# Attention and mixture of experts in one kernel: the second stage's matmuls with plain f32 operands

## The chip, the core and the metric

The kernel runs on one core of a Trainium2 chip. The metric is the device time of one execution in microseconds. Three executions of the kernel before took 203.18, 204.4 and 205.56 us; their median is 204.4.

## The reference

The input x has 32 sequences of 64 tokens, each 256 wide, 2048 tokens in all. Two blocks follow one another, each adding to x.

The first is cross attention: x is normalised per token, projected to queries; a context of 64 tokens per sequence gives keys and values; 16 heads of 16; scores are clipped, masked and put through a softmax; the result goes through Wo, is scaled, normalised again and added.

The second is a mixture of experts on the normalised result:

```python
logits = x @ gate_w.T                       # 8 experts
rw, sel = top_k(softmax(logits), 2); rw = rw / rw.sum()
down = einsum('td,ebd->teb', x, wd) + bd    # 8 experts x 64
h = gelu(down) * combine[:, :, None]
expert_out = einsum('teb,edb->td', h, wu) + combine @ bu
shared = gelu(x @ ws_d.T + bs_d) @ ws_u.T + bs_u
```

All inputs and outputs are f32.

## The kernel before

The program is written by hand for each engine: PE (matmuls), ACT, DVE and POOL (elementwise work), and SP (transfers). Each engine runs its own list in order and waits for semaphores of the others; there is no planner. Weights and x stay in on-chip memory.

**First stage.** Tokens go in 8 chunks of 256 (`NCH`, `CH`). For chunk c, the function `attend` of each engine runs scores, exponentials, capping, weighing with values, denominators, the division (`divide`, L788 and L790), while it already computes queries, keys and values of chunk c + 1 and normalises chunk c + 2. Projections use pairs of rounded operands: a tensor w is split into hi (rounded to f32r, a reduced f32) and lo = w - hi, and a product is three matmuls, hi hi, hi lo, lo hi. The first chunk uses plain f32 operands in some of its matmuls.

**Second stage.** Tokens go in 4 groups of 512 (`NG`, `GR`), function `mix` of each engine. PE transposes normalised tokens (L433) into a bank; ACT takes them as `h2t_hi` (L680) and DVE forms `h2t_lo` (L907). PE multiplies with the down weights, 4 blocks m of 128 outputs, each over 2 blocks k of the contraction (`down`, with `matmul3`), and with shared and gate weights (`shared_and_gates`), 512 columns at a time. ACT applies gelu into `g_sb` (L700). DVE chooses the two experts (`choose`, `combine`); PE spreads the routing weights over rows (`broadcast_combine`); DVE multiplies them in (`weigh_experts`, L964). ACT rounds the result to `gc_hi` (L705), DVE (m = 0, 1, 3) and POOL (m = 2) form `gc_lo` (L970, L1201). PE's `up` then computes output tiles of 128 tokens x 256 columns: first a plain f32 matmul with shared weights and biases (`w5_sb`), then three rounded matmuls for each m. The first call of `up` in a group makes two tiles at once and waits for each m; two more calls make the other two tiles. DVE adds the result to y (L958) and SP stores it.

**The weights of the second stage** are loaded by SP early. During chunk 0, DVE waits for them and rounds the three large ones (`round_weights`, L845), then casts the selector and the identity; POOL forms their lo parts (`weights_rest`, L1175) between its coefficients for chunk 2 and the lo part of that chunk's h (`rest_of_ht`, L1166), which PE's queries of chunk 2 wait for, along with ACT's copy of the values (L629). DVE goes on to split Wo and Wq (L857, L860). All PE matmuls but transposes carry the helper's line L269.

Of the kernel before, what the change touches and what calls it, by code (L numbers as in the profile page):

```python
# [8 lines left out]
NE, BOT = 8, 64  # L9
# [16 lines left out]
POOL_M = 2  # L26
# [13 lines left out]
def xattn_moe(nc, x, ctx_t, mask_t, wq, wk, wv, wo, bo, gamma, beta, rscale, vecs,  # L40
# [6 lines left out]
    with es:  # L47
# [3 lines left out]
        def sem(name):  # L51
            return es.enter_context(nc.semaphore(name))
# [13 lines left out]
        wdn_hi, wdn_lo = sb("wdn_hi", [P, KT, NE * BOT], f32r), sb("wdn_lo", [P, KT, NE * BOT], f32r)  # L66
        wsg_hi, wsg_lo = sb("wsg_hi", [P, KT, SG], f32r), sb("wsg_lo", [P, KT, SG], f32r)
        wup_sb = sb("wup_sb", [P, PM, H])
        wup_hi, wup_lo = sb("wup_hi", [P, PM, H], f32r), sb("wup_lo", [P, PM, H], f32r)
# [50 lines left out]
        h2t_hi, h2t_lo = sb("h2t_hi", [P, 2, KT, GR], f32r), sb("h2t_lo", [P, 2, KT, GR], f32r)  # L120
        g_sb = sb("g_sb", [P, PM, GR])
        gc_hi, gc_lo = sb("gc_hi", [P, PM, GR], f32r), sb("gc_lo", [P, PM, GR], f32r)
# [35 lines left out]
        ffn_rest, wq_split = sem("ffn_rest"), sem("wq_split")  # L158
# [22 lines left out]
        h2t_hi_ready, cr_ready, split_ready = sem("h2t_hi_ready"), sem("cr_ready"), sem("split_ready")  # L181
# [12 lines left out]
        gc_hi_ready, gc_lo_ready, gc_lo2_ready = sem("gc_hi_ready"), sem("gc_lo_ready"), sem("gc_lo2_ready")  # L194
# [72 lines left out]
        def _(pe):  # L267
# [169 lines left out]
            def matmul3(o, w_hi, w_lo, rows, slot):  # L437

                for k in range(KT):
                    matmul(o, w_hi[:, k, rows], h2t_hi[:, slot, k, :], k == 0, False)  # L440
                    matmul(o, w_hi[:, k, rows], h2t_lo[:, slot, k, :], False, False)
                    done = matmul(o, w_lo[:, k, rows], h2t_hi[:, slot, k, :], False, k == KT - 1)
                return done

            def shared_and_gates(g):
                pe.wait_ge(h2t_ready, 2 * g + 2)
                matmul3(b_sg[0:SG, :], wsg_hi, wsg_lo, slice(0, SG), g % 2).then_inc(sg_psum, 1)
# [16 lines left out]
            def down(g, m):  # L464

                if m >= 2:
                    pe.wait_ge(g_ready, PM * g + m - 1)
                matmul3(b_d[m % 2][:, :], wdn_hi, wdn_lo, slice(m * P, (m + 1) * P),
                        g % 2).then_inc(d_psum, 1)
# [104 lines left out]
            pe.wait_ge(split_ready, 3)  # L574
            pe.wait_ge(ffn_rest, 3)
# [8 lines left out]
        def _(act):  # L584
# [118 lines left out]
            def round_weighed(g, m):  # L703
                act.wait_ge(gc_ready, PM * g + m + 1)
                nc.scalar.activation(gc_hi[:, m, :], g_sb[:, m, :], ACT.Copy).then_inc(gc_hi_ready, 1)  # L705

            def mix(g):
                nxt = g < NG - 1
                gelu(g, 0)
                gelu(g, 1)  # L710
                if nxt:
                    take_h2t(2 * g + 2)
                if g == 0:
                    normalise2(3)
                    gelu(g, 2)
                    gelu(g, 3)
                    take_h2t(3)
                    take_combine(g)
                else:
                    take_combine(g)  # L720
                    if nxt:
                        take_h2t(2 * g + 3)
                    gelu(g, 2)
                    round_weighed(g, 0)
                    gelu(g, 3)
                    round_weighed(g, 1)
                for m in range(2 if g else 0, PM):
                    round_weighed(g, m)
# [36 lines left out]
        def _(dve):  # L765
# [103 lines left out]
            def attend(c, prev, after, last=False):  # L869
# [10 lines left out]
                if last:  # L880
                    split_h2t(0)
# [4 lines left out]
                if last:  # L886
                    take_delta(c - 1)
                    split_h2t(1)
# [13 lines left out]

            def split_h2t(c):

                dve.wait_ge(h2t_hi_ready, c + 1)
                part = (slice(0, P), c // 2 % 2, slice(0, KT), slice(c % 2 * CH, (c % 2 + 1) * CH))
                V.tensor_tensor(h2t_lo[part], b_t2[:, :].rearrange("p (k t) -> p k t", k=KT),  # L907
                                h2t_hi[part].bitcast(f32), ALU.subtract).then_inc(h2t_ready, 1)
# [58 lines left out]
            def rest_of_weighed(g, m):  # L967

                dve.wait_ge(gc_hi_ready, PM * g + m + 1)
                V.tensor_tensor(gc_lo[:, m, :], g_sb[:, m, :], gc_hi[:, m, :].bitcast(f32),  # L970
                                ALU.subtract).then_inc(gc_lo_ready, 1)

            def mix(g):
                nxt, after = g < NG - 1, g < NG - 2
                if g == 0:
                    split_h2t(2)
                    combine(0)
                    split_h2t(3)
# [3 lines left out]
                else:  # L982
                    if nxt:
                        split_h2t(2 * g + 2)
                    weigh_experts(g, 0)
                    if nxt:
                        split_h2t(2 * g + 3)
                weigh_experts(g, 1)
                weigh_experts(g, 2)
                if g:  # L990
                    rest_of_weighed(g, 0)
                weigh_experts(g, 3)
                if not g:
                    rest_of_weighed(g, 0)
                rest_of_weighed(g, 1)
                rest_of_weighed(g, 3)
# [86 lines left out]
        def _(pool):  # L1083
# [86 lines left out]
            def weights_rest():  # L1170

                pool.wait_ge(split_ready, 3)
                for n, (hi, lo, w) in enumerate(((wdn_hi, wdn_lo, wdn_sb), (wsg_hi, wsg_lo, wsg_sb),
                                                 (wup_hi, wup_lo, wup_sb))):
                    G.tensor_tensor(lo[:, :, :], w[:, :, :], hi[:, :, :].bitcast(f32),  # L1175
                                    ALU.subtract).then_inc(ffn_rest, 1)
                    pool.wait_ge(ffn_rest, n + 1)

            def attend(c, prev, after, nxt=True):
# [9 lines left out]
                if not prev:  # L1189
                    weights_rest()  # L1190
# [6 lines left out]

            def rest_of_weighed(g):

                pool.wait_ge(gc_hi_ready, PM * g + POOL_M + 1)  # L1200
                G.tensor_tensor(gc_lo[:, POOL_M, :], g_sb[:, POOL_M, :], gc_hi[:, POOL_M, :].bitcast(f32),  # L1201
                                ALU.subtract).then_inc(gc_lo2_ready, 1)
                pool.wait_ge(gc_lo2_ready, g + 1)
# [38 lines left out]
            rest_of_weighed(0)  # L1242
# [6 lines left out]
            rest_of_weighed(1)  # L1249
# [5 lines left out]
            rest_of_weighed(2)  # L1255
            exp_difference(3)
            pool.wait_ge(e2_ready, 4)
            rest_of_weighed(NG - 1)
# [59 lines left out]
```

## Time and profile before

| | |
|---|---|
| median of 3 executions | 204.4 us |
| profiled execution, its own time | 205.37 us |
| its span, first to last instruction | 203.6 us |
| mean granted clock of PE | 0.975 of full |
| busy: PE, DVE, ACT, POOL | 172.3, 150.1, 121.1, 96.3 us |

The profiled execution spends 1.77 us outside its span and lies 0.97 us above the median. The span falls into a start and the first stage up to about 127 us, and the four groups of the second stage after it, the last of which ends near 200 us, followed by the last addition and store. Busy time of PE overlaps between neighbouring matmuls, so throughput is read from starts, not from durations.

### The profile page before, as it was taken

What the parts mean: (1) busy time and instruction counts of PE and PEld (TensorE: products, weight loads), DVE (VectorE), ACT (ScalarE), POOL (GpSimd) and SP (SyncE); (2) the same over time, 40 slices, a digit from 0 to 9 for tenths busy, and PEclk for the clock granted to TensorE, in tenths of its full rate; (3) what the DMA queues carried; (4) which work ended last, traced back from release to release, by engine and by line L of the source; (5) the groups of instructions that cost most, each with busy time, mean ns of one, the idle gap of its engine ahead of it and who ended that gap; (6) DMA issues with size and microseconds to landing.
All of it is one profiled execution on the core that took longest, in us unless ns stands there. A gap on an engine that the chain in (4) does not pass through costs nothing. (4 is left out here: it accounts for less than half of the span.)

```text
span 203.6 us, 4688 instructions
## 1 busy us (share of the span) xinstructions
PE 172.3 (85%) x1716; PEld 140.3 (69%) x1716; DVE 150.1 (74%) x364; ACT 121.1 (59%) x264; POOL 96.3 (47%) x150
## 2 busy tenths in 40 slices
PE   0797467699897979789787887989899999999993
PEld 0576366598786969578676664866885896698692
DVE  1368199838678688899899897998997884855552
ACT  2246519377959599586799445856258446722710
POOL 2310089763574775758754804935198460210020
PEclk9999969679999999999999999999999999999999
DMA  6989120010010100102000000000030003003003
GB/s 204 223 215 372 54 53 0 3 53 5 0 55 0 52 0 0 52 0 50 5 3 0 5 0 5 0 0 0 3 103 0 2 5 103 0 0 103 0 3 103
DMA packets 7616, 9.33 MB, mean 46 GB/s; under 512 B 957, under 2 KB 5782, under 8 KB 7598
## 3 DMA queue, kind: packets, MB, share of 16 engines
q1 hardware_dynamic: 7166, 8.56, 14.0%
q10 hardware_dynamic: 432, 0.53, 0.9%
q8 instruction: 11, 0.18, 0.4%
q14 instruction: 7, 0.06, 0.1%
HBM read 6.99 MB, written 2.10 MB: 45 GB/s over the span
## 5 line engine op out<-in xcount | busy, mean ns | idle before, releaser
L788 DVE RECIPROCAL rden<-bank 128x512 f32<-128x512 f32 x8 | 26.8, 3354 | 3.6 <-PE bank L269 3.6
L782 DVE TENSOR_SCALAR p_sb<-e_sb,e_cap 128x512 f32<-128x512 f32 x32 | 15.9, 504 | 11.2 <-ACT e_sb L636 11.2
L269 PE MATMUL bank_s<-qbd,kt_sb 64*128 64x128 f32 x256 | 19.5, 294 | 0.7 <-issue 0.7
L588 ACT ACTIVATE h_sb<-x_sb,nmr,rstd 128x256 f32<-128x256 f32 (+1 forms) x16 | 8.7, 594 | 18.1 <-POOL nmr L1098 18.1
L636 ACT ACTIVATE e_sb<-bank_s 128x512 f32<-128x512 f32 x32 | 17.4, 603 | 2.1 <-PE bank_s L269 2.0
L269 PEld LDWEIGHTS bank_s<-qbd,kt_sb 64*128 64x128 f32 x256 | 16.4, 196 | 2.7 <-issue 1.3
L269 PE MATMUL bank<-wup_hi,gc_hi 128*128 128x256 f32 x64 | 18.2, 320 | 0.0
L629 ACT ACTIVATE vbd<-bank 64x128 f32<-64x128 f32 x64 | 13.9, 266 | 6.7 <-PE bank L269 6.4
L700 ACT ACTIVATE g_sb<-bank_s,vec_sb 128x512 f32<-128x512 f32 x16 | 11.0, 687 | 11.5 <-PE bank_s L269 11.5
L603 ACT ACTIVATE qbd<-bank,bq_place,const_sb 128x256 f32<-128x256 f32 x30 | 14.5, 563 | 5.1 <-PE bank L269 5.1
L269 PE MATMUL bank<-p_sb,vbd 128*32 128x64 f32 x512 | 12.0, 229 | 5.6 <-DVE p_sb L782 5.6
L1152 POOL TENSOR_TENSOR ctx_lo<-ctx_sb,ctx_hi 128x512 fp32r<-128x512 f32 x7 | 9.2, 1314 | 15.5 <-DVE ctx_hi L867 14.7
L269 PE MATMUL bank<-wup_lo,gc_hi 128*128 128x256 f32 x64 | 15.6, 279 | 0.0
L1201 POOL TENSOR_TENSOR gc_lo<-g_sb,gc_hi 128x512 fp32r<-128x512 f32 x4 | 5.4, 1339 | 20.9 <-ACT gc_hi L705 20.9
L269 PEld LDWEIGHTS bank<-p_sb,vbd 128*32 128x32 f32 x512 | 8.5, 113 | 9.6 <-DVE p_sb L782 6.8
L617 ACT ACTIVATE kt_sb<-bank,bk_par,const_sb 128x256 f32<-128x256 f32 x28 | 13.4, 557 | 1.1 <-PE bank L269 1.1
L674 ACT ACTIVATE h_sb<-y_sb,nmr,rstd 128x256 f32<-128x256 f32 x16 | 8.6, 601 | 9.0 <-POOL nmr L1145 8.9
L269 PE MATMUL bank<-ht_hi,wq_hi 128*128 128x256 f32 x24 | 8.0, 332 | 7.0 <-ACT vbd L629 4.8
L1159 POOL TENSOR_TENSOR ctxn_lo<-ctxn,ctxn_hi 128x512 fp32r<-128x512 f32 x6 | 8.6, 1427 | 11.1 <-ACT ctxn_hi L641 11.1
L269 PE MATMUL bank_s<-h2t_hi,wdn_hi 128*128 128x512 f32 x32 | 13.4, 420 | 0.0
L269 PE MATMUL bank_s<-h2t_hi,wdn_lo 128*128 128x512 f32 x32 | 12.6, 395 | 0.0
L269 PEld LDWEIGHTS bank<-wup_hi,gc_hi 128*128 128x128 f32 x64 | 12.1, 188 | 0.8 <-ACT gc_hi L705 0.2
(160 smaller groups left out, 531.1 us busy)
## 6 DMA issues: line engine op xcount, KB each, us to landing
ctx_sb<-in_ctx_t SPq DMA_DIRECT2D x8, 256.0 KB, 2.6
out_y<-y_sb SPq DMA_DIRECT2D x8, 256.0 KB, 2.1
x_sb<-in_x SPq DMA_DIRECT2D x1, 1024.0 KB, 11.7
x_sb<-in_x SPq DMA_DIRECT2D x2, 256.0 KB, 4.4
x_sb<-in_x SPq DMA_DIRECT2D x1, 512.0 KB, 9.1
wdn_sb<-in_wdn SPq DMA_DIRECT2D x1, 512.0 KB
wup_sb<-in_wup SPq DMA_DIRECT2D x1, 512.0 KB
wk_sb<-in_wk ACTq DMA_DIRECT2D x1, 256.0 KB, 3.1
```

Source lines behind the costliest of these rows:

```text
L269: return nc.tensor.matmul(o, w, m, start=first, stop=last)
L588: done = nc.scalar.activation(h_sb[:, t, :], tile(x_sb, c, t), ACT.Identity, bias=nmr1[:, t:t + 1], scale=rstd1[:, t:t + 1])
L603: done = nc.scalar.activation(qbd[:, slot, hf, j, :], src, ACT.Identity, bias=bq_place[:, hf, j:j + 1], scale=place[:, j:j + 1])
L617: done = nc.scalar.activation(kt_sb[:, hf, :, par, :], b_k[:, hf * CH:(hf + 1) * CH].rearrange("p (b s) -> p b s", s=S), ACT.Identity, bia ...
L629: done = nc.scalar.activation(vbd[S * par:S * par + S, 2 * g + n, :, par, :], src.rearrange("p (q d) -> p q d", d=HD), ACT.Copy)
L636: nc.scalar.activation(e_sb[:, b % 2, :].rearrange("p (h r q) -> p r h q", h=KT, r=2), src[:, b % 2], ACT.Exp, scale=SCORE_SCALE).then_inc ...
L674: done = nc.scalar.activation(h2_sb[:, n % TPG, :], tile(y_sb, c, t), ACT.Identity, bias=nmr2[:, n:n + 1], scale=rstd2[:, n:n + 1])
L700: nc.scalar.activation(g_sb[:, m, :], b_d[m % 2][:, :], ACT.Gelu, bias=vec_sb[:, C_BD + m:C_BD + m + 1]).then_inc(g_ready, 1)
L782: V.tensor_scalar(p_sb[:, b, :, :, :].rearrange("p h j s -> p (h j s)"), e_sb[:, b % 2, :], e_cap[:, bass.ds(c * BPC + b, 1)], E_LO, ALU.m ...
L788: V.reciprocal(rden[:, :], b_den[:, :]).then_inc(rden_ready, 1)
L1152: G.tensor_tensor(ctx_lo[:, :, :], ctx_sb[:, :, :], ctx_hi[:, :, :].bitcast(f32), ALU.subtract).then_inc(ctx_lo_ready, 1)
L1159: G.tensor_tensor(ctxn_lo[:, :, :], ctxn[:, :, :], ctxn_hi[:, :, :].bitcast(f32), ALU.subtract).then_inc(ctxn_lo_ready, 1)
```

## The change

In the second stage the three matmuls on rounded parts become one matmul on plain f32 operands, for gates and shared weights, for down and for up. `h2t` is one f32 tensor that ACT copies out of the bank, and `up` reads `g_sb` after the routing weights are multiplied in. All hi and lo tensors of this stage go, with the operations that make them: three casts on DVE and three differences on POOL for the weights; for each group two differences of h2t and three of the weighed values on DVE, one on POOL, and four rounding copies on ACT. PE's waits follow. No transfer changes. The first stage's own rounded products stay.

```diff
-            def matmul3(o, w_hi, w_lo, rows, slot):
+            def from_h2t(o, w, rows, slot):
                 for k in range(KT):
-                    matmul(o, w_hi[:, k, rows], h2t_hi[:, slot, k, :], k == 0, False)
-                    matmul(o, w_hi[:, k, rows], h2t_lo[:, slot, k, :], False, False)
-                    done = matmul(o, w_lo[:, k, rows], h2t_hi[:, slot, k, :], False, k == KT - 1)
+                    done = matmul(o, w[:, k, rows], h2t[:, slot, k, :], k == 0, k == KT - 1)
                 return done
...
                 for m in range(PM):
                     if wait:
-                        pe.wait_ge(gc_hi_ready, PM * g + m + 1)
+                        pe.wait_ge(gc_ready, PM * g + m + 1)
                     for o, tok in zip(outs, toks):
-                        matmul(o, gc_hi[:, m, tok], wup_hi[:, m, :], False, False)
-                        matmul(o, gc_hi[:, m, tok], wup_lo[:, m, :], False, False)
-                for m in range(PM):
-                    if wait and m == POOL_M:
-                        pe.wait_ge(gc_lo2_ready, g + 1)
-                    elif wait:
-                        pe.wait_ge(gc_lo_ready, (PM - 1) * g + m + (m < POOL_M))
-                    for o, tok in zip(outs, toks):
-                        done = matmul(o, gc_lo[:, m, tok], wup_hi[:, m, :], False, m == PM - 1)
+                        done = matmul(o, g_sb[:, m, tok], wup_sb[:, m, :], False, m == PM - 1)
...
-                nc.scalar.activation(h2t_hi[:, c // 2 % 2, :, c % 2 * CH:(c % 2 + 1) * CH],
+                nc.scalar.activation(h2t[:, c // 2 % 2, :, c % 2 * CH:(c % 2 + 1) * CH],
                                      b_t2[:, :].rearrange("p (k t) -> p k t", k=KT),
-                                     ACT.Copy).then_inc(h2t_hi_ready, 1)
+                                     ACT.Copy).then_inc(h2t_ready, 1)
...
                 dve.wait_ge(ffn_w_in, 16 * 5)
-                for hi, w in ((wdn_hi, wdn_sb), (wsg_hi, wsg_sb), (wup_hi, wup_sb)):
-                    V.tensor_copy(hi[:, :, :], w[:, :, :]).then_inc(split_ready, 1)
...
-                if not prev:
-                    weights_rest()
```

The calls and bodies of `round_weighed` (ACT), `split_h2t` and `rest_of_weighed` (DVE), `weights_rest` and `rest_of_weighed` (POOL), and PE's waits for the weight splits ahead of the last chunk, are removed in the same way.

## Rows read from the trace of the kernel before

**Rows 1.** The page: busy us, share of span, instructions; granted clock in 40 slices.

```profile
PE 172.3 (85%) x1716; PEld 140.3 (69%) x1716; DVE 150.1 (74%) x364; ACT 121.1 (59%) x264; POOL 96.3 (47%) x150
...
PEclk9999969679999999999999999999999999999999
```

**Rows 2.** The page: shares of the chain of waits by engine.

```profile
PE 33%; DVE 10%; ACT 1%; issue 1%
```

**Rows 3.** Windows, groups 0 and 1: length, busy us (instructions) by engine, clock, DMA.

```profile
126.90:148.30 21.40, 20.12 (x118) 15.87 (x115) 20.18 (x60) 12.14 (x20) 10.91 (x16) 1.00 0.00 1
148.30:166.40 18.10, 18.01 (x108) 13.96 (x107) 15.23 (x54) 10.50 (x18) 12.78 (x19) 1.00 0.09 30
```

**Rows 4.** Timeline of PE, down products of group 1: start us, us, instruction.

```profile
148.33 0.40 PE L269 MATMUL bank_s<-h2t_hi,wdn_hi 128*128 128x512 f32 x1
...
151.13 0.60 PE L433 MATMUL bank<-const_sb,h_sb 128*128 128x128 f32 x4
```

**Rows 5.** Timeline of PE, first up batch of group 1.

```profile
159.22 0.47 PE L269 MATMUL bank<-wup_hi,gc_hi 128*128 128x256 f32 x1
...
159.65 0.28 PE L269 MATMUL bank<-wup_hi,gc_hi 128*128 128x256 f32 x1
...
161.30 1.10 PE L269 MATMUL bank<-wup_hi,gc_lo 128*128 128x256 f32 x8
162.33 0.41 PE L452 MATMUL bank<-const_sb,lg_sb 8*128 8x8 f32 x4
```

**Rows 6.** Timeline of PE, values of the first chunk.

```profile
14.72 1.89 PE L269 MATMUL bank<-wv_sb,ctx_sb 128*128 128x256 f32 x8
```

**Rows 7.** Groups by line: busy us, mean ns of one | idle before.

```profile
L970 DVE TENSOR_TENSOR gc_lo<-g_sb,gc_hi 128x512 fp32r<-128x512 f32 x12 | 10.2, 883 | 0.0
...
L705 ACT ACTIVATE gc_hi<-g_sb 128x512 fp32r<-128x512 f32 x16 | 9.6, 628 | 4.9 <-DVE g_sb L964 4.9
...
L907 DVE TENSOR_TENSOR h2t_lo<-bank,h2t_hi 128x512 fp32r<-128x512 f32 x8 | 5.5, 684 | 1.3 <-ACT h2t_hi L680 1.1
...
L269 PE MATMUL bank<-wv_sb,ctx_sb 128*128 128x256 f32 x8 | 1.9, 379 | 0.0
```

**Rows 8.** Timeline of PE, first up batches of groups 0 and 3, and what follows.

```profile
139.72 0.39 PE L269 MATMUL bank<-wup_hi,gc_hi 128*128 128x256 f32 x1
...
144.18 0.41 PE L452 MATMUL bank<-const_sb,lg_sb 8*128 8x8 f32 x4
...
192.71 0.47 PE L269 MATMUL bank<-wup_hi,gc_hi 128*128 128x256 f32 x1
...
196.21 0.59 PE L269 MATMUL bank<-w_sb,hs_sb 89*128 89x256 f32 x2
```

**Rows 9.** Timeline of POOL, ACT, DVE, PE before the queries of chunk 2.

```profile
29.88 2.44 POOL L1175 TENSOR_TENSOR wdn_lo<-wdn_sb,wdn_hi 128x1024 fp32r<-128x1024 f32 x1
...
36.06 1.26 POOL L1166 TENSOR_TENSOR ht_lo<-ht_sb,ht_hi 128x512 fp32r<-128x512 f32 x1
...
33.58 1.77 ACT L629 ACTIVATE vbd<-bank 64x128 f32<-64x128 f32 x8
...
30.11 2.76 DVE L857 TENSOR_TENSOR wq_lo<-wq_sb,wq_hi 128x512 fp32r<-128x512 f32 x1
...
37.47 0.55 PE L269 MATMUL bank<-ht_hi,wq_hi 128*128 128x256 f32 x1 [2.13 <-POOL ht_lo L1166]
```

**Rows 10.** Windows around the start of those queries, columns as before.

```profile
34.00:37.40 3.40, 1.16 (x16) 1.00 (x16) 3.37 (x2) 2.41 (x9) 3.24 (x2) 0.91 0.00 0
37.40:43.40 6.00, 5.93 (x61) 5.34 (x61) 2.40 (x8) 2.57 (x5) 4.02 (x6) 0.50 0.13 30
```

**Rows 11.** Timeline of DVE and PE: divisions of chunks 1 and 2, queries of chunk 3.

```profile
48.13 3.36 DVE L788 RECIPROCAL rden<-bank 128x512 f32<-128x512 f32 x1 [0.72 <-PE bank L269]
...
59.89 3.36 DVE L788 RECIPROCAL rden<-bank 128x512 f32<-128x512 f32 x1 [0.72 <-PE bank L269]
...
51.91 0.39 PE L269 MATMUL bank<-ht_hi,wq_hi 128*128 128x256 f32 x1 [0.77 <-ACT vbd L629]
```

More of the change, by code:

```diff
@@ L25 @@
 POOL_CHUNKS = (4, 6)
-POOL_M = 2
 NP = 3
@@ L118, in xattn_moe @@
         h2_sb = sb("h2_sb", [P, TPG, H])
-        h2t_hi, h2t_lo = sb("h2t_hi", [P, 2, KT, GR], f32r), sb("h2t_lo", [P, 2, KT, GR], f32r)
+        h2t = sb("h2t", [P, 2, KT, GR])
         g_sb = sb("g_sb", [P, PM, GR])
-        gc_hi, gc_lo = sb("gc_hi", [P, PM, GR], f32r), sb("gc_lo", [P, PM, GR], f32r)
         hs_sb = sb("hs_sb", [P, 2, GR])
@@ L157, in xattn_moe @@
         ctxn_hi_ready, ctxn_lo_ready, wo_split = sem("ctxn_hi_ready"), sem("ctxn_lo_ready"), sem("wo_split")
-        ffn_rest, wq_split = sem("ffn_rest"), sem("wq_split")
+        wq_split = sem("wq_split")
         ht_hi_ready, ht_lo_ready = sem("ht_hi_ready"), sem("ht_lo_ready")
@@ L180, in xattn_moe @@
         h2_ready, t2_psum, h2t_ready = sem("h2_ready"), sem("t2_psum"), sem("h2t_ready")
-        h2t_hi_ready, cr_ready, split_ready = sem("h2t_hi_ready"), sem("cr_ready"), sem("split_ready")
+        cr_ready = sem("cr_ready")
         sg_psum, lg_ready, lt_psum, lt_ready = (sem("sg_psum"), sem("lg_ready"), sem("lt_psum"),
@@ L193, in xattn_moe @@
         yp_norm, yp_gamma, yp_ready = sem("yp_norm"), sem("yp_gamma"), sem("yp_ready")
-        gc_hi_ready, gc_lo_ready, gc_lo2_ready = sem("gc_hi_ready"), sem("gc_lo_ready"), sem("gc_lo2_ready")
         u_psum, out_ready = sem("u_psum"), sem("out_ready")
@@ L446, in shared_and_gates @@
                 pe.wait_ge(h2t_ready, 2 * g + 2)
-                matmul3(b_sg[0:SG, :], wsg_hi, wsg_lo, slice(0, SG), g % 2).then_inc(sg_psum, 1)
+                from_h2t(b_sg[0:SG, :], wsg_sb, slice(0, SG), g % 2).then_inc(sg_psum, 1)
             def logits_to_tokens(g):
@@ L467, in down @@
                     pe.wait_ge(g_ready, PM * g + m - 1)
-                matmul3(b_d[m % 2][:, :], wdn_hi, wdn_lo, slice(m * P, (m + 1) * P),
-                        g % 2).then_inc(d_psum, 1)
+                from_h2t(b_d[m % 2][:, :], wdn_sb, slice(m * P, (m + 1) * P), g % 2).then_inc(d_psum, 1)
             def broadcast_combine(g, m):
@@ L573, in _ @@
             pe.wait_ge(sel_ready, 1)
-            pe.wait_ge(split_ready, 3)
-            pe.wait_ge(ffn_rest, 3)
             attend(NCH - 1, 1, True, False, False)
@@ L701, in gelu @@
                                      bias=vec_sb[:, C_BD + m:C_BD + m + 1]).then_inc(g_ready, 1)
-            def round_weighed(g, m):
-                act.wait_ge(gc_ready, PM * g + m + 1)
-                nc.scalar.activation(gc_hi[:, m, :], g_sb[:, m, :], ACT.Copy).then_inc(gc_hi_ready, 1)
             def mix(g):
@@ L723, in mix @@
                     gelu(g, 2)
-                    round_weighed(g, 0)
                     gelu(g, 3)
-                    round_weighed(g, 1)
-                for m in range(2 if g else 0, PM):
-                    round_weighed(g, m)
                 if nxt:
@@ L879, in attend @@
                     round_weights()
-                if last:
-                    split_h2t(0)
                 if isinstance(c, int) and c >= NCH - 4:
@@ L887, in attend @@
                     take_delta(c - 1)
-                    split_h2t(1)
                 cap(c, 2)
@@ L900, in attend @@
                 divide(c)
[L903 to L908, printed above, removed]
             def choose(g):
@@ L965, in weigh_experts @@
                                 ALU.mult).then_inc(gc_ready, 1)
[L967 to L971, printed above, removed]
             def mix(g):
@@ L975, in mix @@
                 if g == 0:
-                    split_h2t(2)
                     combine(0)
-                    split_h2t(3)
                     take_delta(NCH - 1)
@@ L982, in mix @@
                 else:
-                    if nxt:
-                        split_h2t(2 * g + 2)
                     weigh_experts(g, 0)
-                    if nxt:
-                        split_h2t(2 * g + 3)
                 weigh_experts(g, 1)
                 weigh_experts(g, 2)
-                if g:
-                    rest_of_weighed(g, 0)
                 weigh_experts(g, 3)
[L993 to L996, printed above, removed]
                 if after:
@@ L1168, in rest_of_ht @@
                 pool.wait_ge(ht_lo_ready, c - 1)
[L1170 to L1177, printed above, removed]
             def attend(c, prev, after, nxt=True):
@@ L1196, in exp_difference @@
                 G.tensor_tensor(e2[:, :], base_e[:, :], dl[:, :], ALU.pow).then_inc(e2_ready, 1)
[L1198 to L1203, printed above, removed]
             for n, (dst, value) in enumerate(((neg_half, -0.5), (base_e, float(np.e)))):
@@ L1241, in _ @@
             coef_y(4, 5)
-            rest_of_weighed(0)
             pool.wait_ge(stats2, 6)
@@ L1248, in _ @@
             coef_delta(NCH - 1)
-            rest_of_weighed(1)
             for c in (6, 7):
```

5 lines of the change are left out of this document (removed).

## The prediction

> **What bounds the kernel now.** I read the busy shares first: PE is the busiest engine, at 85%, and its granted clock is full except in a few slices near the start [rows 1]. The chain of waits names it too: PE carries 33% of the span, DVE 10% [rows 2]. Shares are averages, so I then cut the second stage into its groups of 512 tokens. In group 0 PE is busy 20.12 of 21.40 us, in group 1 18.01 of 18.10 [rows 3]. So stage two is bounded by what PE streams, not by the engines that prepare operands. The change touches every large PE operation of that stage, so the question is what one plain f32 matmul costs against three rounded ones. Last I read the start of stage one, where the weight splits of the second stage are made, on the timeline.
>
> **PE, one set of matmuls.** Rounded operands, 512 columns: twelve matmuls start between 148.33 and 151.13, so one takes 0.233 us and three take 0.70 [rows 4]. Rounded, 256 columns: 14 start from 159.65 up to 161.30, 0.118 each, three 0.35 [rows 5]. Plain f32 appears in the first chunk, where four matmuls of 256 columns are eight records: 1.89 us in all [rows 6], the last of them 0.379 long [rows 7], so seven intervals take 1.51, 0.216 per record. A plain matmul is two records: 0.432 for 256 columns. That is the nearest row; no plain matmul of 512 columns is in the trace. Its lower bound is that of the rounded kind, 2 x 0.233 = 0.47; its upper is twice the 256 one, 0.864. I take 0.86, since both sizes of the rounded kind cost the same per column. So a set of 512 columns gets dearer by 0.16 us, one of 256 by 0.08.
>
> There are 32 sets in the down products (4 groups x 4 m x 2 k), 8 in the gates and 64 in the up products (4 groups x 4 tiles x 4 m). 40 x 0.16 + 64 x 0.08 = 6.4 + 5.1 = **+11.5 us** of PE time. Weight loads fall from 312 to 208 and stay under the matmuls.
>
> A page of the Trainium skill, "Perfetto Trace Analysis", section Engine Utilization, gives the array half its output rate for FP32_LOW_HIGH; by that, an estimate, a 512 set would take about 0.43 us and the change would save PE time. The record here is two per matmul and each at half rate [rows 6, 7], a quarter in all; I keep 0.86 and carry the other as a rival.
>
> **What PE no longer waits for.** Gone are the rounding copies on ACT (9.6 us), the differences on DVE (10.2 and 5.5 us) [rows 7], and one in four of the up stage's differences on POOL. Nearly all of it lies beside a full PE and is worth nothing there. It is worth something where up starts. In group 0 its first 24 matmuls (two token tiles, after the two plain bias rows) run from 139.72 to 144.18 [rows 8], 4.46 us, of which streaming is 24 x 0.118 = 2.8; they wait for rounded values and then differences. Plain, the same batch is 8 x 0.432 = 3.46, and it waits only for the weighted values, which DVE has, undelayed by its own differences, before each is needed. So this batch gets 1.0 shorter, where my sum has 0.64 longer: 1.64 back. In groups 1 and 2 the batch takes 3.11 (159.22 to 162.33) [rows 5] against 3.46, 0.29 back each. In group 3 it takes 3.50 (192.71 to 196.21) [rows 8] against 3.46: 0.68 back. Of group 0's 1.28 us of PE idle [rows 3] I count the half outside that batch as back too, 0.6: there PE stands for the last difference of h2t and for the routing weights, and longer down products cover both. Back in all: 1.64 + 0.58 + 0.68 + 0.6 = 3.5. **Stage two: +11.5 - 3.5 = +8.0.** Bounds: +9.3 if groups 1 to 3 give nothing back, and +5.6 if the change-overs from plain to rounded operands vanish as well: the first two matmuls after the plain bias rows take 0.43 from 159.22, not 0.24 [rows 5], and I count 0.15 at some 16 places, 2.4 in all. (The 0.47 as the price of a set is rival 5.) Removed adders on DVE, ACT and POOL cost nothing and gain nothing elsewhere. One cover to name: up now reads g_sb, which the next group's gelu overwrites, but that gelu waits for a down product queued behind up on PE, so no new stall. h2t is announced by ACT at once, ahead of DVE's 0.68 us difference; transposes behind it only get easier.
>
> **Stage one, the weight splits.** POOL makes three weight differences between 29.88 and 36.06, and only then, 36.06 to 37.32, the difference of h for chunk 2. PE's queries of chunk 2 wait 2.13 us for exactly that and start at 37.47 [rows 9]. Without the splits POOL can begin when ACT has rounded h, which ACT does right ahead of its copy of the values, begun at 33.58; 1.26 us later POOL is done, near 34.9. What is late next is ACT's copy of the values, 33.58 + 1.77 = 35.35 [rows 9], which the same queries also wait for. So queries start at about 35.4: **-2.07**, not POOL's 6.2. DVE loses three casts before its split of Wq and Wo, and one difference of that split took 2.76 us beside POOL's large ones [rows 9]; between nothing and 2.76 plus the casts, I take that it reaches the division about 2 us sooner, since that step was slow only beside POOL, and so stays ahead of the earlier queries. That is the same 2 us, not a second gain. All DMAs stay: the weights still load, and the wait for them stays ahead of the selector cast.
>
> Then the clock. After PE was busy 1.16 of the 3.40 us before the queries, the granted clock is 0.50 from 37.4 to 43.4 [rows 10], that is 1.2 GHz. From the start of the queries (37.47) to that chunk's division (48.13) it takes 10.66 us; the next chunk, at full clock, takes from 51.91 to 59.89, 7.98 us [rows 9, 11]. So the low stretch costs 2.68. With queries at 35.4 the wait of 2.13 shrinks to about 0.1, less than the 0.77 before the next chunk's queries [rows 11], where the clock held. I take it as gone: **-2.68**. The Trainium skill's page "TensorE: Matmul & The Clock Gate", Part 1, says activity opens the gate and idleness closes it; by it the 2.68 come back, without it they don't. Chunks after this one repeat a pattern that starts earlier, so the gain is kept. Bounds of stage one: 0 (another wait, such as the context's arrival, ends last anyway) and -8.9 (POOL's whole 6.2 and the clock).
>
> **Sum.** -2.07 - 2.68 + 8.0 = +3.25 on an execution of 205.37 us: 208.6. That execution stands 0.97 above the median of 204.4; median plus the sum is 207.65. I take **208.0**, between them.
>
> **Rivals.**
> 1. The clock falls again in the same stretch: only 2.07 is given back, about 210.7. For it: PE stays half idle around the first division. Against: the next chunk held full clock with 0.77 of idle. 14%.
> 2. Nothing comes back in stage one because another wait ends at the same time: 208.0 + 4.75 = 212.7. Against it: the copy of values ends at 35.35 and all else I found ends sooner. 7%.
> 3. Stage two costs its lower bound, since change-overs between operand kinds vanish: +5.6 - 4.75 = +0.85, about 205.3 to 206.2. For it: PE's first matmul after a change of kind starts late in many places. 14%.
> 4. POOL's 6.2 us come off the path whole: 8.0 - 8.9 = -0.9, about 204. It needs ACT's copy to move too, and its source, the value product on PE, doesn't wait for POOL. 6%.
> 5. The other side: a plain matmul streams its two records at full rate. Place: all 104 sets; price: a set costs two rounded matmuls instead of three, 40 x 0.233 + 64 x 0.118 = 16.9 us less on PE. With stage one about 183, and somewhat above if DVE then binds. It decides from a 512-column record below 0.41 us: 40 x (2r - 0.70) + 64 x (r - 0.35) - 3.5 = 4.75 gives r = 0.41. Against it: 0.216 for 256 columns makes 0.43. 3%. (The rule of the Trainium skill's page "Perfetto Trace Analysis" named above is this case.)
>
> **How the numbers follow.** The forecast has the remaining 56%, its own spread 206 to 209.7. A measurement of this kernel can tell about 1% from no change, so slower means above 206.4 and faster below 202.4. Slower: most of the forecast (0.48) and rivals 1 and 2, 0.69. Same: the rest of the forecast, rival 3 and most of rival 4, 0.25. Faster: rival 5 and the tail of 4, 0.06. The range 205.2 to 210.9 holds the forecast and rivals 1 and 3, and leaves out 2, 4 and 5.
>
> **What would show it.** Right: plain matmuls of 512 columns as two records about 0.43 apart; groups 1 and 2 some 2.5 us longer than 18.1; up's first batch of group 0 near 3.5 us; queries of chunk 2 near 35.4 with the clock at 1.00 until 43; its division near 43.4 instead of 48.13. Wrong: records of 512 columns well off 0.43; a clock of 0.50 in 36 to 43; PE idle at up for the weighted values; a group 0 that grows by more than 1 us.

## The result and the profile of the kernel after

The changed kernel takes 209.84 us (median; 209.05 to 210.09). The kernel before, run beside it on the same chip, takes 204.73 (203.18 to 205.56). The ratio is 1.0252, interval [1.0183, 1.0321]; in two later comparisons it was 1.0297 [1.0228, 1.0366] (the same kernel) and 1.0308 [1.0261, 1.0354] (the same kernel with one wait added). So it is slower, by 2.5 to 3%, against a forecast of 208.0 with a range of 205.2 to 210.9. Two executions, one of 974 us in experiment 5 and one of 321 us of the kernel before beside it, are left out of the ratios and ranges. The profiled execution took 210.09 us, with a span of 208.3 against 203.6 before: 4.7 us more, where the sum had said 3.25.

First the page of the kernel after: busy time by engine, the granted clock in 40 slices, the chain by engine, and two groups by line (busy us, mean ns of one | idle before).

```profile
PE 180.2 (87%) x1612; PEld 131.9 (63%) x1612; DVE 135.0 (65%) x341; ACT 111.9 (54%) x248; POOL 84.6 (41%) x143
...
PEclk9999969999999999999999999999999999999999
...
PE 41%; DVE 6%; ACT 1%; issue 0%
...
L263 PE MATMUL bank_s<-h2t,wdn_sb 128*128 128x512 f32 x64 | 29.8, 601 | 0.0
L263 PE MATMUL bank<-wup_sb,g_sb 128*128 128x256 f32 x128 | 29.6, 379 | 0.0
```

Against [rows 1] every engine except PE does less, and PE does 7.9 us more with fewer instructions. PE's share of the chain rises from 33% [rows 2] to 41%. Of the three slices with a clock of 0.6 or 0.7 one is left.

Second, the windows of groups 0 and 1 (length, busy us and instructions by engine, clock, DMA), each from its first down tile to that of the next group.

```profile
122.70:144.80 22.10, 22.10 (x92) 14.21 (x89) 17.09 (x55) 11.02 (x18) 11.43 (x18) 1.00 0.00 0
144.80:166.10 21.30, 20.99 (x82) 12.54 (x81) 14.88 (x48) 8.35 (x14) 10.25 (x17) 1.00 0.08 27
```

Beside [rows 3]: group 0 grew by 0.7 us and no idle time is left in it; group 1 grew by 3.2 and now has 0.3 us of idle time where it had 0.1.

Third, the start of stage one on the timeline of DVE, POOL, ACT and PE; it answers to [rows 9] and [rows 11].

```profile
28.32 0.69 DVE L828 TENSOR_TENSOR wq_lo<-wq_sb,wq_hi 128x512 fp32r<-128x512 f32 x1
...
33.12 1.27 POOL L1109 TENSOR_TENSOR ht_lo<-ht_sb,ht_hi 128x512 fp32r<-128x512 f32 x1 [4.05 <-ACT ht_hi L578]
...
33.25 1.77 ACT L610 ACTIVATE vbd<-bank 64x128 f32<-64x128 f32 x8 [0.28 <-PE bank L263]
...
35.08 0.39 PE L263 MATMUL bank<-ht_hi,wq_hi 128*128 128x256 f32 x1 [0.77 <-ACT vbd L610]
...
43.05 3.36 DVE L761 RECIPROCAL rden<-bank 128x512 f32<-128x512 f32 x1 [0.71 <-PE bank L263]
...
55.34 3.36 DVE L761 RECIPROCAL rden<-bank 128x512 f32<-128x512 f32 x1 [0.71 <-PE bank L263]
```

POOL now idles 4.05 us until ACT has rounded h. The queries of chunk 2 start at 35.08 and wait for ACT's copy of the values, not for POOL. The division of chunk 1 is at 43.05 in place of 48.13, 5.08 us earlier. Chunk 2 gives 0.53 of that back: from one division to the next it takes 12.29 us in place of 11.76. From the division of chunk 2 on every chunk runs at its old pace, and the first down tile starts at 122.71 in place of 126.91, though the gates ahead of it got 0.33 longer.

The second stage by group, from the first down tile of one to that of the next, the last one to the end of its last burst (start plus busy). The kernels below the first two come from the experiments.

| kernel | group 0 | group 1 | group 2 | group 3 | sum |
|---|---|---|---|---|---|
| before | 21.42 | 18.14 | 18.00 | 15.55 | 73.11 |
| after | 22.10 | 21.28 | 20.98 | 17.65 | 82.01 |
| only up plain | 21.04 | 21.88 | 19.38 | 16.57 | 78.87 |
| only up plain, POOL held | 21.06 | 19.39 | 19.39 | 16.56 | 76.40 |
| only down and gates plain | 22.26 | 19.60 | 19.60 | 16.88 | 78.34 |
| after, unread parts | 22.10 | 20.99 | 20.98 | 17.66 | 81.73 |
| after, POOL held | 22.11 | 20.98 | 20.98 | 17.66 | 81.73 |
| before, up free of its wait | 19.84 | 21.03 | 18.13 | 15.02 | 74.02 |

So in the two profiled executions the change costs 8.90 in these groups and 0.33 in the gates ahead of them, 9.2 in all, and gains 4.5 in stage one: +4.7. The cost hardly differs between executions (82.01 here, 82.03 in a second trace of the changed kernel). The gain does: in that second trace the first down tile starts at 121.82.

### The profile page after: what moved, and what is told of

Same layout as the page of the kernel before. It is cut to its first block and busy times, and to the rows that moved or that the text cites. A ratio compares the mean times of both kernels' runs of the same rounds, so it can differ in the third digit from the quotient of the medians.

```text
span 208.3 us, 4428 instructions
## 1 busy us (share of the span) xinstructions
PE 180.2 (87%) x1612; PEld 131.9 (63%) x1612; DVE 135.0 (65%) x341; ACT 111.9 (54%) x248; POOL 84.6 (41%) x143
## 2 busy tenths in 40 slices
DMA packets 7615, 9.31 MB, mean 45 GB/s; under 512 B 957, under 2 KB 5782, under 8 KB 7598
## 5 line engine op out<-in xcount | busy, mean ns | idle before, releaser
L263 PE MATMUL bank_s<-h2t,wdn_sb 128*128 128x512 f32 x64 | 29.8, 601 | 0.0
L263 PE MATMUL bank<-wup_sb,g_sb 128*128 128x256 f32 x128 | 29.6, 379 | 0.0
L263 PEld LDWEIGHTS bank<-wup_sb,g_sb 128*128 128x128 f32 x128 | 24.3, 190 | 3.3
L263 PEld LDWEIGHTS bank_s<-h2t,wdn_sb 128*128 128x128 f32 x64 | 11.5, 190 | 12.0 <-issue 11.7
L263 PE MATMUL bank_s<-qbd,kt_sb 64*128 64x128 f32 x256 | 18.6, 285 | 0.0
L263 PEld LDWEIGHTS bank_s<-qbd,kt_sb 64*128 64x128 f32 x256 | 15.5, 187 | 1.8 <-issue 0.2
L919 DVE TENSOR_TENSOR y_sb<-bank,y_sb 128x512 f32<-128x512 f32 x8 | 5.5, 692 | 13.5 <-PE bank L263 13.5
L925 DVE TENSOR_TENSOR g_sb<-g_sb,bank 128x512 f32<-128x512 f32 x10 | 6.4, 684 | 10.5 <-PE bank L263 10.5
L263 PE MATMUL bank<-ht_hi,wq_hi 128*128 128x256 f32 x24 | 7.4, 309 | 6.1 <-ACT vbd L610 6.1
```

The source lines that it names most:

```text
L263: return nc.tensor.matmul(o, w, m, start=first, stop=last)
```

## Experiments

The theory: a plain set, that is one plain f32 matmul in place of three rounded ones, costs PE 0.16 us (512 columns) or 0.08 (256) more, and some of it comes back where up no longer waits; the start gains about 4.5 us because POOL's weight differences and the low clock behind them are gone. Rivals: the start's gain has another source or is none; the lighter load of the vector engines matters by itself; the clock falls for another reason.

**1. The splits kept, but spread.** The kernel before with POOL's weight differences cut in five, one behind each of the chunks 1 to 5.

```diff
-                if not prev:
-                    weights_rest()
                 if after:
                     rest_of_ht(c + 2)
...
+            for c in range(1, NCH - 4):
+                attend(c, True, True)
+                weights_rest(c - 1)
```

> Second stage as before (rounded). POOL's three weight differences are cut into five pieces and made one per chunk in chunks 1 to 5, after the difference of h, instead of all in chunk 0. My theory (the start loses a wait of PE and a stretch at half clock, 4.5 us together, and the second stage pays for plain operands): 204.7 - 4.5 = 200.2 us, queries of chunk 2 near 35.1, clock 1.00 from 36 to 43. Rival (what helps is that POOL and DVE have less to do in all, or the gain belongs to the plain second stage): 204 to 205, as the work is only moved.

Measured: 201.68 us (200.32 to 201.91), ratio 0.9889 [0.9846, 0.9931]. The profiled execution took 201.54. Its timeline of PE:

```profile
35.64 0.39 PE L269 MATMUL bank<-ht_hi,wq_hi 128*128 128x256 f32 x1 [0.77 <-ACT vbd L629]
```

The same start, with a clock of 1.00 from 35 to 44 and the division of chunk 1 at 43.62, and all rounded products kept. So the start's gain comes from where POOL's differences stand and needs no plain products. By chunk 7 the division is 3.8 us earlier than before (123.79 against 127.60) and not 4.2 as in the changed kernel: chunks 3 to 5, with pieces behind them, are 0.1 to 0.2 us longer each. This kernel is faster than both others. The 200.2 expected were not reached: by medians it gains 2.1 us (201.68 against 203.8), not 4.5. POOL's loop over the chunks is written out for the pieces.

**2. The splits back, unread.** The changed kernel with the three casts on DVE and the three differences on POOL again at the start.

```diff
+                for hi, w in ((wdn_hi, wdn_sb), (wsg_hi, wsg_sb), (wup_hi, wup_sb)):
+                    V.tensor_copy(hi[:, :, :], w[:, :, :]).then_inc(split_ready, 1)
...
+                if not prev:
+                    weights_rest()
                 if after:
                     rest_of_ht(c + 2)
```

> The changed kernel, with the three casts on DVE and the three weight differences on POOL put back in chunk 0 where they were; nothing reads them. My theory: the start loses its 4.5 us again, 209.8 + 4.5 = 214.3 us, with POOL's difference of h ending near 37.3. Rival (the start's gain comes from elsewhere): 209.8.

Measured: 213.27 us (212.79 to 214.6), ratio 1.0492 [1.0424, 1.0559]. PE's timeline, then the window of 35 to 44 us:

```profile
37.34 0.55 PE L266 MATMUL bank<-ht_hi,wq_hi 128*128 128x256 f32 x1 [2.14 <-POOL ht_lo L1114]
```

```profile
35.00:44.00 9.00, 6.86 (x81) 6.26 (x79) 5.28 (x11) 5.41 (x12) 6.65 (x9) 0.81 0.11 32
```

The old wait of 2.13 [rows 9] is back, and the clock is at 0.81 in a stretch where the changed kernel has 1.00. Against the changed kernel's 209.8 the start is worth 3.5 us by medians, 3.1 by spans (211.4 against 208.3). That is less than the 4.5 against the profiled execution of before, because here the low clock lasted less long: 0.50 in 38 to 40, but 0.88 in 40 to 42 and 1.00 after. From the queries (37.34) to the division (46.65) it takes 9.31 us, where the kernel before took 10.66 and the next chunk there, at full clock, 7.98. So after a wait of the same length the low clock cost 1.33 here and 2.68 there.

**3. Only up plain.** Down and gates keep their three products.

```diff
-                        matmul(o, gc_hi[:, m, tok], wup_hi[:, m, :], False, False)
-                        matmul(o, gc_hi[:, m, tok], wup_lo[:, m, :], False, False)
...
+                        done = matmul(o, g_sb[:, m, tok], wup_sb[:, m, :], False, m == PM - 1)
```

> Only the up products take plain operands; gates and down stay rounded, with the weight splits that these need. From the two traces the up stretches of the four groups change by -0.2, +1.3, +1.4 and +0.8 = +3.3 us. POOL has 3.3 of its 6.2 us of splits left, which should end before ACT has rounded h, so the start gives 3.5 to 4.5: 203.5 to 204.5 us. Rival (the start gives in proportion to the work removed, 43% of 4.5): 206.

Measured: 208.68 us (207.28 to 209.26), ratio 1.026 [1.0203, 1.0317], above what theory and rival gave. The table shows where: group 1 took 21.88 us against 19.38 for group 2, which does the same work. PE in group 1, then DVE and POOL:

```profile
150.37 0.39 PE L457 MATMUL bank<-ident_h,parts 128*24 128x128 bf16 x4 [1.26 <-DVE parts L935]
...
152.03 0.63 PE L431 MATMUL bank<-const_sb,h_sb 128*128 128x128 f32 x4 [1.27 <-DVE h2t_lo L889]
```

```profile
145.63 1.14 DVE L919 TENSOR_TENSOR r<-e,r 128x4 f32<-128x4 f32 x1
...
146.91 1.28 DVE L924 TENSOR_TENSOR w<-eq,r 128x32 f32<-128x32 f32 x1
148.22 1.32 DVE L927 TENSOR_TENSOR comb<-w 128x32 f32<-128x32 f32 x1
...
145.44 1.30 POOL L1099 TENSOR_TENSOR y_sb<-y_sb,gamma_sb 128x512 f32<-128x512 f32 x1
146.82 1.31 POOL L1102 TENSOR_TENSOR y_sb<-y_sb,x_sb 128x512 f32<-128x512 f32 x1
148.21 1.28 POOL L1073 TENSOR_TENSOR x_sb<-x_sb,beta_sb 128x512 f32<-128x512 f32 x1
```

Each of these three tiny operations of DVE ends within 0.06 us of the end of a POOL operation. POOL, without its difference for up, reaches its three two-input operations (times gamma, plus x, plus beta) 1.3 us after group 1's first down tile instead of 3.9, and the combine of group 1 comes to lie beside them. PE then waits twice: for the combined gates, and for the difference of h2t queued behind the combine on DVE.

**4. Only down and gates plain.**

```diff
-                matmul3(b_d[m % 2][:, :], wdn_hi, wdn_lo, slice(m * P, (m + 1) * P),
-                        g % 2).then_inc(d_psum, 1)
+                from_h2t(b_d[m % 2][:, :], wdn_sb, slice(m * P, (m + 1) * P), g % 2).then_inc(d_psum, 1)
```

> Only gates and down take plain operands; the up products stay rounded, with their weight split. From the two traces all but the up stretches of the second stage change by +5.9 us; POOL has 2.7 of 6.2 us of splits left, so the start gives its 4.5: 206.2 us. Rival (in proportion, 57% of 4.5): 208.

Measured: 207.05 us (206.62 to 208.71), ratio 1.0194 [1.0124, 1.0264]. The stage grew by 5.23 us and the gates ahead of it by 0.3, together 5.6, where the prediction's terms for this half make 6.4 - 0.6 = 5.8. The division of chunk 1 is at 43.05, as in the changed kernel: the start gives its gain whole, though POOL keeps 2.7 us of its differences. The median lies between theory (206.2) and rival (208) and would not have told.

**5. The vector work back, unread.** The changed kernel with the rounding copies and differences of the weighed values again in their old places, on a weight tile. The differences of h2t stay out.

```diff
+            def round_weighed(g, m):
+                if m == POOL_M and g:
+                    act.wait_ge(gc_lo2_ready, g)
+                act.wait_ge(gc_ready, PM * g + m + 1)
+                nc.scalar.activation(gc_hi[:, m, :], wdn_sb[:, m % 2, :], ACT.Copy).then_inc(gc_hi_ready, 1)
```

> The changed kernel with stage two's sixteen rounding copies on ScalarE, twelve differences on VectorE and four on GpSimd put back in their old places, all of them on a weight tile, so that they wait for the weighing as before but nobody reads them (about 9.4 us of ScalarE, 8.2 us of VectorE and 6.2 us of GpSimd). Theory (TensorE sets stage two, the taken-out vector work gave nothing but the wait of up's first batch for it, and that wait is gone as long as nobody reads): within 0.7 us of the changed kernel, 209.3 to 210.5. Rival (the vector engines' lighter load is worth something by itself, or the other way round their earlier order is what collides in group 1): over 1 us off the changed kernel, slower by the first, faster by the second.

Measured: 209.42 us (209.1 to 210.81), ratio 1.0275 [1.0206, 1.0345]; groups 0, 2 and 3 are as long as the changed kernel's to 0.01 us. The changed kernel in the same comparison:

> The changed kernel once more, as what the run with the unread parts is compared with on the same chip: 209.0 to 210.2 by every theory.

It took 209.73 us (209.24 to 209.8). So 24.8 us of work on ACT, DVE and POOL cost nothing in stage two. Group 1 is even 0.29 us shorter with it: POOL, later by its difference, starts its two-input operations at 149.88, after the combine (147.59 to 149.38).

**6. PE kept busy in the wait.** The kernel before with four unread plain products of 256 columns between the scores of chunk 1 and the queries of chunk 2. PE's loop over the chunks is written out for that.

```diff
                 scores(0, slot)
+                for _ in range(4 if isinstance(c, int) and c == 1 else 0):
+                    matmul(b_o[:, 0:H], wk_sb[:, 0, 0:P], wq_sb[:, 0, :])
...
-            with nc.tensor.Fori(1, NCH - 3, 2) as i:
+            for i in range(1, NCH - 3, 2):
```

> The kernel before with four unread plain-f32 products (512-column records, about 3.5 us of TensorE) put between the scores of chunk 1 and the queries of chunk 2, where TensorE waits for GpSimd. Theory (the half-clock stretch from 37.4 to 43.4 us comes from TensorE's idling in that wait, and costs 2.7 us): granted clock 1.00 from 36 to 43, queries of chunk 2 still near 37.5, division of chunk 1 near 45.4 in place of 48.1, time 201.5 to 202.5. Rival (the clock falls there for another reason, or the stretch costs nothing in the end): clock 0.50 there as before and 203.5 to 204.5. Where executions of the kernel before lie at 202.5 without the stretch, the gain against its median is the smaller one of the two, about 1.5.

Measured: 202.87 us (201.62 to 203.42), ratio 0.9947 [0.9909, 0.9986]. PE's timeline, and the window of 35 to 44:

```profile
35.69 1.99 PE L269 MATMUL bank<-wq_sb,wk_sb 128*128 128x256 f32 x8
37.34 0.47 PE L269 MATMUL bank<-ht_hi,wq_hi 128*128 128x256 f32 x1
```

```profile
35.00:44.00 9.00, 9.00 (x122) 8.19 (x124) 6.42 (x14) 6.50 (x17) 6.69 (x9) 1.00 0.12 32
```

The queries start where they did, the clock stays at 1.00 (0.62 in this stretch of the kernel before), and the division of chunk 1 comes at 45.40 in place of 48.13: 2.73 us, of which 0.13 is the earlier start of the queries, beside the term of 2.68. The written-out loop is not what helps: from the division of chunk 1 to that of chunk 2 it takes 11.87 us, before 11.76. The other traces agree. In the three where PE waits 2.1 to 2.7 us at this place (before, experiments 2 and 8) the clock from 35 to 44 is 0.62, 0.81 and 0.81; in the other nine it is 1.00. The span is 2.7 shorter. The medians differ by only 0.7, less than the 1.5 expected. The kernel before took 202.0 to 205.7 us over its 43 other executions in these comparisons. Six of them have the mean granted clock of the profiled one, 0.975, and take 204.5 to 205.5 us; the other 37 have 0.979 to 1.00, with a median of 203.7. So the profiled execution of 205.37 is one of the few with so much low clock, and against a usual one the 2.68 are not there to win in full.

**7. Only up plain, and POOL held.**

```diff
+                if c == 6:
+                    pool.wait_ge(comb_ready, 2)
                 y_tiles = chunk(y_sb, c).rearrange("p (t d) -> p t d", d=H)
```

> The plain-up kernel (only up plain; 208.7) with one wait added: GpSimd starts its multiplication by gamma of chunk 6 only after VectorE has combined group 1's gates. Theory (in the plain-up kernel VectorE's small two-input operations of that combine each wait out one of GpSimd's two-input operations, 1.14, 1.28 and 1.32 us in place of 0.2, and the combine's late end holds TensorE in group 1 for 2.5 us): combine in about 2.2 us, TensorE's waits at combine-to-rows and at the transposition under it gone, group 1 back from 21.9 to about 19.5 us, time 206.0 to 206.7. Rival (group 1 is long for its plain products alone): 208.2 to 209.0, group 1 still near 21.9.

Measured: 205.18 us (203.48 to 206.39), ratio 1.0088 [1.0043, 1.0132], somewhat under the 206.0 to 206.7 expected. DVE's combine, and POOL:

```profile
144.77 0.16 DVE L919 TENSOR_TENSOR r<-e,r 128x4 f32<-128x4 f32 x1
...
145.08 0.18 DVE L924 TENSOR_TENSOR w<-eq,r 128x32 f32<-128x32 f32 x1
145.30 0.19 DVE L927 TENSOR_TENSOR comb<-w 128x32 f32<-128x32 f32 x1
...
146.41 1.30 POOL L1101 TENSOR_TENSOR y_sb<-y_sb,gamma_sb 128x512 f32<-128x512 f32 x1 [1.91 <-DVE parts L935]
```

One wait more on POOL makes group 1 2.49 us shorter, 19.39 where 19.5 was expected. This is the kernel in which plain up can be priced without the collision: +3.29 us over the four groups, where the prediction's terms for up make 5.1 - 2.9 = 2.2.

**8. Up freed of its wait alone.** The kernel before; up's rounded products read the rounded tokens instead of the weighed values, and wait only for the weighing. It leaves out the experts' product, so its output is not the reference's.

```diff
-                        pe.wait_ge(gc_hi_ready, PM * g + m + 1)
+                        pe.wait_ge(gc_ready, PM * g + m + 1)
                     for o, tok in zip(outs, toks):
-                        matmul(o, gc_hi[:, m, tok], wup_hi[:, m, :], False, False)
+                        matmul(o, h2t_hi[:, g % 2, m % KT, tok], wup_hi[:, m, :], False, False)
```

> The kernel before with up's forty-eight rounded products per group kept in number and shape, but fed from the rounded parts of the transposed tokens, so that they wait only for the weighing, as the plain ones do; the rounding copies and differences of the weighed experts still run in their places, on a weight tile, and nobody reads them. What the wait of up's first batch is worth, by itself. By the prediction's term (1.64 in group 0, 0.6 idle there, 0.58 in groups 1 and 2 together, 0.68 in group 3: 3.5 us): from the start of group 0's first down tile to the end 69.6 us in place of 73.1, and 3 to 4 us under the kernel before. By the reading of the changed kernel's trace (the first rounded record of a batch starts while the bias rows still stream, so the 0.29 counted for each of groups 1 to 3 is not there; what can be won is idle time alone): about 2.3 us, 70.8 in place of 73.1, and 2 to 2.5 us under the kernel before. If group 1's combine comes to lie beside GpSimd's two-input operations here too, group 1 alone is longer than before, by up to 2.5 us.

Measured: 204.49 us (201.64 to 205.74), ratio 0.9971 [0.9935, 1.0008]; the profiled execution took 205.74. Neither expected number came out (2 to 4 us under the kernel before). The profiled execution is the longest of eleven; nine of them have a mean granted clock of 0.971 to 0.975, the two with 0.992 and 0.998 took 203.31 and 201.64 us. From its start to the next group's first down tile, up in group 0 got 1.57 us shorter (138.31 to 146.21 against 138.86 to 148.33), the term of 1.64. In groups 1 and 2 it takes 8.03 each against 8.03 and 7.90: nothing came back there. Group 3 is 0.53 shorter. But group 1 gave 2.89 us away, and not by a collision: the combine runs at its usual pace here.

```profile
152.86 0.63 PE L433 MATMUL bank<-const_sb,h_sb 128*128 128x128 f32 x4 [1.27 <-DVE h2t_lo L905]
...
153.95 0.77 PE L269 MATMUL bank_s<-h2t_hi,wdn_hi 128*128 128x512 f32 x1
154.52 0.63 PE L269 MATMUL bank_s<-h2t_lo,wdn_hi 128*128 128x512 f32 x1
154.94 0.63 PE L269 MATMUL bank_s<-h2t_hi,wdn_lo 128*128 128x512 f32 x1
```

```profile
153.90:156.80 2.90, 2.90 (x8) 1.81 (x7) 1.82 (x3) 1.35 (x3) 2.50 (x5) 0.52 0.00 0
```

Set against the start of stage two, 0.5 us earlier in this execution than in that of the kernel before, PE reaches group 1's first down tile 1.6 us sooner and DVE its combine no sooner. PE waits 1.27 us for the difference of h2t behind the combine, and then streams a down tile at a clock of 0.52, its records 0.43 us apart in place of 0.23. What was taken from one wait went into the next one. In the changed kernel that next wait doesn't exist, since the difference of h2t is gone as well. That fits its group 0 keeping the gain.

**9. The changed kernel with POOL held.** The edit of number 7 on the changed kernel.

> The changed kernel with GpSimd's multiplication by gamma of chunk 6 held until VectorE has combined group 1's gates. Theory (the three operations of 1.10, 1.25 and 1.27 us in that combine, which wait out GpSimd's, cost the changed kernel only the 0.22 us for which TensorE waits at combine-to-rows): combine in about 2.2 us, that wait gone, 209.3 to 209.8. Rival (the late combine costs more, through what is queued under it): group 1 shorter by over 0.6 us and 208.3 to 209.1.

Measured: 209.51 us (208.79 to 210.92), ratio 1.0308 [1.0261, 1.0354]. Group 1 takes 20.98, like group 2, instead of 21.28. So in the changed kernel the collision costs 0.30 us and no more.

## Why the prediction was right, and the term that was not

**The price of a plain set: right.** PE's timeline after, group 1:

```profile
144.81 3.60 PE L263 MATMUL bank_s<-h2t,wdn_sb 128*128 128x512 f32 x8
148.25 0.60 PE L427 MATMUL bank<-const_sb,h_sb 128*128 128x128 f32 x4
...
156.80 1.13 PE L263 MATMUL bank<-w_sb,hs_sb 89*128 89x256 f32 x4
157.77 3.62 PE L263 MATMUL bank<-wup_sb,g_sb 128*128 128x256 f32 x16
161.32 0.41 PE L444 MATMUL bank<-const_sb,lg_sb 8*128 8x8 f32 x4
```

Eight records of 512 columns take 144.81 to 148.25, 0.430 each, where 0.43 was worked out from the 256-column kind. Sixteen of 256 columns take 157.77 to 161.32, at most 0.222 each. Rival 5 falls by these rows: a set of 512 columns takes 0.86 us against 0.233 for one rounded matmul. The Trainium skill's page "Perfetto Trace Analysis", section Engine Utilization, states half the output rate for FP32_LOW_HIGH; as the price of a whole plain matmul that does not agree with the 0.86, and each of its two records, at 0.430 us, is near half the rate of the rounded one. The page "FP8 and Floating Point Precision" of the Trainium skill, section TensorE Precision Notes, has true FP32 as four passes, and that agrees with the ratio of 3.7.

**Stage two: the mechanism right, one term mis-sized.** By group, predicted and measured: gates ahead +0.32 and +0.33; group 0 +0.64 and +0.68; group 1 +2.59 and +3.14; group 2 +2.59 and +2.98; group 3 +1.88 and +2.10. Together +8.0 and +9.2. Group 0's first batch of up takes 136.50 to 140.05, 3.55 us, beside the 3.46 of the sum. That group's +0.68 holds two small misses that cancel: 1.44 came back in the batch, bias rows included, where 1.64 was counted, and 0.73 ahead of it where 0.6 was. The step that failed is the "0.29 back each" of groups 1 and 2, and with it part of the 0.68 in group 3. The batch was cut at its first rounded record [rows 5], but the plain bias rows ahead of it are then still streaming. From the bias rows on, the batch after takes 156.80 to 161.32, 4.52 us; before, it took 158.44 to 162.33, 3.89. It grew by 0.63, the whole difference in streaming (8 x 0.08). There was no waiting in it to give back. Experiment 8 shows the same from the other side: without the wait, up in groups 1 and 2 is no shorter. Only idle time of PE comes back, and in up only group 0 (1.57) and group 3 (0.53) had some. The other half of group 1's miss is the collision of DVE's combine with POOL's two-input operations (0.30 by experiment 9), a new wait that the prediction didn't have: it counted the removed adders as costing nothing. In the kernel with only up plain that same wait was 2.5 us.

**Stage one: the wait and the clock right, the sum partly luck.** Queries at 35.08 (35.4 predicted), next late ACT's copy of the values, division of chunk 1 at 43.05 (43.4), clock 1.00 from 35 to 44. From queries to division it takes 7.97 us, 2.69 less than before, the term of 2.68. The gain up to the first down tile, without the gates, is 4.5 us beside 4.75, but two things that the prediction didn't have nearly cancel in it. This execution of the changed kernel is 0.43 ahead already before a weight is cast: POOL's difference of the context starts at 25.15, before at 25.58. And chunk 2 gives 0.53 back, where the prediction had the gain kept: the queries of chunk 3 start 4.33 us after the division of chunk 1, before 3.78. Why was not tried. Experiments 1, 2 and 6 take the start apart: POOL's place gives the wait, PE's idling in it the low clock. The rule cited from the Trainium skill's page "TensorE: Matmul & The Clock Gate", Part 1, that idleness closes the gate, agrees with experiment 6, where work without use kept the clock at 1.00. The size is another matter: the low clock behind this wait cost 2.68 in the profiled execution of before and 1.33 in experiment 2.

**The rivals.** Rival 1 (the clock falls again) didn't happen: the clock is 1.00 from 35 to 44. By the time alone it could not have been told, as its 210.7 lies nearer to the 209.84 than the 208.0 does. Rival 2 (no gain in stage one) didn't happen either. Rival 3 (the change-overs vanish) falls: group 2 grew by 2.98 us, where the streaming of its sets alone says 2.88, and nothing was taken off. Rival 4 falls because ACT's copy of the values, 33.25 + 1.77 = 35.02, ends last, right ahead of the queries.

**The sum.** Against the profiled 205.37 the terms as measured give +9.2 - 4.5 = +4.7, 210.1, and the profile says 210.09. By medians the change costs more: 5.1 us (209.84 against 204.73) and, in the later comparison of the same two kernels, 6.2 (209.73 against 203.55), which fits a profiled execution of before that lost more to the low clock than most (experiment 6). The sum of +3.25 was short by 1.2 in stage two and, against a usual execution, counted too much for the clock. The forecast was set midway between the profiled execution and the median, which took away another 0.6.

## What to carry to other kernels

On a stage that one engine fills, price a change by that engine's record spacing, and count as won back only the gaps in which it is idle, measured from the last instruction before the gap and not from the start record of the next group. A removed operation on a side engine moves all that is queued behind it: look at which two-input operations of VectorE and GpSimd then come to lie side by side, and who waits for the later one. And if a gain comes from an operation that left a crowded place, try moving it away without the rest of the change: the spread splits alone gave 1.1% where the whole change cost 2.5%.

## What the runs showed of the hardware that was not expected

A two-input operation of VectorE on 4 to 32 columns waits out a two-input operation of GpSimd: 1.10 to 1.32 us in place of 0.16 to 0.19, each ending within 0.06 us of GpSimd's. The ones between them keep their 0.19, as they start where GpSimd goes from one operation to the next. The changed kernel's own combine shows it too, DVE first, then POOL and PE:

```profile
146.16 1.10 DVE L898 TENSOR_TENSOR r<-e,r 128x4 f32<-128x4 f32 x1
...
147.40 1.25 DVE L903 TENSOR_TENSOR w<-eq,r 128x32 f32<-128x32 f32 x1
...
148.80 1.27 DVE L907 TENSOR_TENSOR parts<-w 128x32 bf16<-128x32 f32 x1
...
145.97 1.26 POOL L1072 TENSOR_TENSOR y_sb<-y_sb,gamma_sb 128x512 f32<-128x512 f32 x1
147.31 1.29 POOL L1075 TENSOR_TENSOR y_sb<-y_sb,x_sb 128x512 f32<-128x512 f32 x1
148.68 1.33 POOL L1046 TENSOR_TENSOR x_sb<-x_sb,beta_sb 128x512 f32<-128x512 f32 x1
...
150.79 0.39 PE L451 MATMUL bank<-ident_h,parts 128*24 128x128 bf16 x4 [0.22 <-DVE parts L914]
```

The Trainium skill's page "SBUF — State Buffer", section Who interferes with whom, states that a VectorE instruction with two SBUF inputs contends with a GpSimd instruction that reads SBUF, over a pair of ports that they share under an exclusive lock. For GpSimd's two-input operations the rows agree. For its tensor-scalar operations, which read y from SBUF too, they don't. In the kernel of experiment 8, two such operations of GpSimd run from 149.00 to 151.55, and VectorE's combine beside them at its usual pace (only a cast took 0.43 us):

```profile
149.34 0.22 DVE L935 TENSOR_TENSOR r<-e,r 128x4 f32<-128x4 f32 x1
...
149.71 0.18 DVE L940 TENSOR_TENSOR w<-eq,r 128x32 f32<-128x32 f32 x1
149.93 0.19 DVE L943 TENSOR_TENSOR comb<-w 128x32 f32<-128x32 f32 x1
...
149.00 2.55 POOL L1123 TENSOR_SCALAR y_sb<-y_sb,mean_o,coef_d 128x256 f32<-128x256 f32 x2
```

The clock's fall is not decided by the length of one wait alone. In experiment 8 one marked wait of 1.27 us was followed by a clock of 0.52; in experiment 3 two such waits, 1.26 and 1.27, with little between them, left it at 1.00. Nor does the length of the wait give the length of the low stretch (experiment 2). What else decides was not tried.
